# Tokenizer of a fused image-and-text network on eight cores: softmax without the key bias, division behind the pixel sums, inverse roots by Newton steps on VectorE

## The diff under test

The bias of the keys adds the same number to the 16 scores of a patch, which a softmax over them cancels, so `kb`, `t0`, `c0` and `s2` go. The exponentials are multiplied by `rp` without being divided; their sums are inverted beside that, spread over the channels by 8 small matmuls (`denominators`) and multiplied onto the pixel sums in `agb`. The bias of the values, which was added there, is projected once at the start and joined with `projb` into `pb`. The inverse root of the first pair (`rr`) is computed on VectorE from an integer start value and three Newton steps; that of the second pair stays on GpSimd. The second pair's pixels arrive in four transfers instead of one, and its four patch sums are all made on GpSimd, where VectorE made two. Steps 0 and 1 of the second pair's `queries` move out of the softmax into `values`; `back_deviations`, `output(0)` and `patches(1)` move; the counts of `keep_busy` change.

```diff
     weights(TOK_COLS, SEL_COLS, "w_sel")
-    sp.dma_start(xb[1][:, :], x[1]).then_inc(s["x_next"], 16)
+    for q in range(PARTS):
+        sp.dma_start(part_of(xb[1][:, :], q), part_of(x[1], q)).then_inc(s[f"x_next{q}"], 16)
...
 
-    def next_patches():
-
-        pl.wait_ge(s["x_next"], 16)
-        pixels = xb[1][:, 2048:4096].rearrange("p (a t) -> p a t", t=4)
-        pl.tensor_tensor(r1, pixels[:, :, 0:2], pixels[:, :, 2:4], ALU.add).then_inc(s["r1"], 1)
-        pl.wait_ge(s["r1"], 1)
-        pl.tensor_tensor(r2[:, :, :, :].rearrange("p a s w -> p (a s w)"), r1[:, :, 0], r1[:, :, 1], ALU.add).then_inc(s["r2"], 1)
-        pl.wait_ge(s["r2"], 1)
-        pl.tensor_tensor(r3[:, :, :, :], r2[:, :, 0:2], r2[:, :, 2:4], ALU.add).then_inc(s["r3"], 1)
-        pl.wait_ge(s["r3"], 1)
-        pl.tensor_tensor(rf[:, 128:256].rearrange("p (a w) -> p a w", w=16), r3[:, :, 0], r3[:, :, 1], ALU.add).then_inc(s["rf_pool"], 1)
+    def next_patches(q):
+
+        pl.wait_ge(s[f"x_next{q}"], 16)
+        pixels = part_of(xb[1][:, :], q).rearrange("p (a t) -> p a t", t=4)
+        pairs, at = r1[:, 0:256], slice(4 * (q % 2), 4 * (q % 2) + 4)
+        pl.tensor_tensor(pairs, pixels[:, :, 0:2], pixels[:, :, 2:4], ALU.add).then_inc(s["r1"], 1)
+        pl.wait_ge(s["r1"], q + 1)
+        pl.tensor_tensor(r2[:, at].rearrange("p a s w -> p (a s w)"), pairs[:, :, 0], pairs[:, :, 1], ALU.add).then_inc(s["r2"], 1)
+        pl.wait_ge(s["r2"], q + 1)
+        pl.tensor_tensor(r3[:, at], r2[:, at, 0:2], r2[:, at, 2:4], ALU.add).then_inc(s["r3"], 1)
+        pl.wait_ge(s["r3"], q + 1)
+        pl.tensor_tensor(rf[:, 64 * q:64 * q + 64].rearrange("p (a w) -> p a w", w=16), r3[:, at, 0], r3[:, at, 1], ALU.add)\
+            .then_inc(s["rf_pool"], 1)
...
 
     deviation(0)
-    spread_deviations(0)
     pl.wait_ge(s["rfT"], 1)
-    next_patches()
+    for q in range(PARTS):
+        next_patches(q)
     patch_sum(0, 0)
...
     pe.matmul(misc[:, 128:256], W("center"), wv0[:, :], start=True, stop=True)
-    pe.matmul(misc[:, 256:257], W("tk"), W("kvb"), start=True, stop=True)
     pe.matmul(misc[:, 257:258], W("tv"), W("kvb"), start=True, stop=True).then_inc(s["wcent"], 1)
-    zero_products(11)
+    zero_products(4)
+    pe.wait_ge(s["vbx"], 1)
+    pe.matmul(misc[:, 384:512], vbx[:, :], W("tproj"), start=True, stop=True).then_inc(s["pb_ps"], 1)
+    zero_products(6)
 
     def keep_busy(count, scores_read=0):
...
-            if m == 1 and c == 0:
-                patches(1)
         mm.then_inc(s["stat_mm"], 1)
 
     def stats_back(m):
         pe.wait_ge(s["stT"], m + 1)
         if m == 0:
...
-        if m == 1:
-            pe.wait_ge(s["rf_pool"], 1)
-        pe.wait_ge(s["rf"], (PARTS, PARTS + 2)[m])
+        pe.wait_ge(s[("rf", "rf_pool")[m]], PARTS)
         wait_for(pe, s["qx"], 2 * m)
...
             pe.wait_ge(s["e_val"], NT)
-        keep_busy((6, 14)[n], n + 1)
-        pe.wait_ge(s["rp"], n + 1)
+        if n == PAIRS - 1:
+            keep_busy(14, n + 1)
         pe.wait_ge(s["agb"], n + 1)
         pe.wait_ge(s["w_rest"], 16)
-        if n < PAIRS - 1:
-            pe.wait_ge(s["st"], n + 2)
         for j, w in enumerate(("tproj", "tprojs")):
             mm = pe.matmul(misc[:, 128 * j:128 * j + 128], agb[:, 128 * j:128 * j + 128], W(w), start=True, stop=True)
...
     def back_deviations(n):
-        pe.wait_ge(s["c0"], n + 1)
+        pe.wait_ge(s["st"], n + 1)
+        wait_for(pe, s["po"], n)
         for j in range(4):
             pe.wait_ge(s["rrep"], 4 * n + j + 1)
...
                 keys(n, pair)
-            if pair == HALF:
+            if pair == 3:
                 back_deviations(n)
...
                     mm = pe.matmul(sps[group:group + 32, :], W("sel", 128 * c + group, 32), tb[(pair - 1) % 2][side][:, :],
                                    start=(rows_of(c) == group), stop=(rows_of(c) > group))
                 mm.then_inc(s["s_ps"], 1)
-            if pair == 2:
-                pe.wait_ge(s["t0"], n + 1)
-                if n == 0:
-                    pe.wait_ge(s["st"], 1)
-                wait_for(pe, s["po"], n)
-                for p in range(HALF):
-                    for c in chunks(p):
-                        group = rows_of(c) // 32 * 32
-                        mm = pe.matmul(misc[group:group + 32, 0:32], W("sel", 128 * c + group, 32), t0[:, 32 * c:32 * c + 32],
-                                       start=(rows_of(c) == group), stop=(rows_of(c) > group))
-                mm.then_inc(s["c0_ps"], 1)
+
+    def denominators(n):
+
+        if n < PAIRS - 1:
+            pe.wait_ge(s["st"], n + 2)
+        else:
+            pe.wait_ge(s["e_rest"], 2)
+        pe.wait_ge(s["rz"], n + 1)
+        for c in range(CH):
+            mm = pe.matmul(misc[:, 256 + 32 * c:288 + 32 * c], W("selT", 128 * c, 128), rz[:, :], start=True, stop=True)
+        mm.then_inc(s["rz_ps"], 1)
+
     def values(n, last):
         for pair in range(HALF):
...
                 else:
                     stats_back(n + 1)
-                    keep_busy(4, n + 1)
+                keep_busy(0 if last else 4, n + 1)
                 pe.wait_ge(s["p2"], n + 1)
+            elif not last:
+                keep_busy(3, n + 1)
             for side, c in enumerate(chunks(pair)):
                 first = rows_of(c) // 32 * 32
...
                     pe.wait_ge(s["e_val"], 2)
                 pe.matmul(bps[side][:, :], Wr("selT", group, 128 * c, 128), p2[group, :], start=True, stop=True).then_inc(s["b_ps"], 1)
+            if pair == 2:
+                denominators(n)
             if not last and pair == 2:
                 transposed_queries(n + 1)
             if not last and pair == 3:
...
     stats(1)
+    patches(1)
     values(0, False)
     keys(1, 0)
+    output(0)
     keys(1, 1)
-    output(0)
     scores(1)
     values(1, True)
     output(1)
-    keep_busy(22)
+    keep_busy(12)
 
 @block.scalar
 def _(act):
     def squares(m, q):
-        act.wait_ge(s[f"x_in{q}"] if m == 0 else s["x_next"], 16)
+        act.wait_ge(s[f"x_{('in', 'next')[m]}{q}"], 16)
         wait_for(act, s["stat_mm"], m)
         act.activation(part_of(sq[:, :], q), part_of(xb[m][:, :], q), ACT.Square).then_inc(s["sq"], 1)
...
     def ratios(n):
-        act.wait_ge(s["c0_ps"], n + 1)
-        act.copy(c0[:, :, :], each(misc[:, 0:32], 32, 4)).then_inc(s["c0"], 1)
         act.wait_ge(s["rr"], n + 1)
         for j in range(4):
             act.copy(rrep[:, j].rearrange("p a b c -> p (a b) c"),
                           rr[:, j].rearrange("p a b -> p (a b)").unsqueeze(2).broadcast_to([128, 2 * CH, 8])).then_inc(s["rrep"], 1)
+
+    def inverse_deviations(n):
         act.wait_ge(s["rr_ps"], n + 1)
...
     means(0)
     queries(0)
     products(0)
+    ratios(0)
     squares(1, 0)
     squares(1, 1)
     squares(1, 2)
+    inverse_deviations(0)
     squares(1, 3)
-    ratios(0)
-    patches(1)
     exponentials(0)
     means(1)
-    act.wait_ge(s["r2"], 1)
+    patches(1)
+    act.wait_ge(s["r2"], PARTS)
     values(0, 0)
     values(0, 1)
...
     v.tensor_copy(wv[:, :], misc[:, 128:256])
-    v.tensor_copy(kb[:, :], misc[:, 256:257])
     v.tensor_copy(vb[:, :], misc[:, 257:258]).then_inc(s["wready"], 1)
     v.wait_ge(s["wready"], 1)
+    v.tensor_copy(vbx[:, :], vb[:, :].broadcast_to([128, 128])).then_inc(s["vbx"], 1)
+    v.wait_ge(s["pb_ps"], 1)
+    v.tensor_tensor(pb[:, :], misc[:, 384:448], W("projb"), ALU.add).then_inc(s["pb"], 1)
 
     def spreads(m, step):
         if step == 0:
...
             v.tensor_scalar(va[:, :, :, :], m2[:, :, :, :], 0.0, EPS, ALU.max, ALU.add).then_inc(s["vae"], 1)
+
+    def inverse_root():
+
+        x_, y_, u_ = (va[:, :, :, :].rearrange("p a b c -> p (a b c)"), rr[:, :, :, :].rearrange("p a b c -> p (a b c)"), nu[:, :])
+        v.wait_ge(s["vae"], 1)
+        v.tensor_scalar(ny[:, :].bitcast(mybir.dt.int32), x_.bitcast(mybir.dt.int32), -0.5, 1597463007.0, ALU.mult, ALU.add)\
+            .then_inc(s["newton"], 1)
+        for k in range(3):
+            v.wait_ge(s["newton"], 3 * k + 1)
+            v.tensor_tensor(nx[:, :], x_, ny[:, :], ALU.mult).then_inc(s["newton"], 1)
+            v.wait_ge(s["newton"], 3 * k + 2)
+            v.scalar_tensor_tensor(u_, nx[:, :], -0.5, ny[:, :], ALU.mult, ALU.mult).then_inc(s["newton"], 1)
+            v.wait_ge(s["newton"], 3 * k + 3)
+            v.scalar_tensor_tensor(y_ if k == 2 else ny[:, :], u_, 1.5, ny[:, :], ALU.add, ALU.mult).then_inc(s["rr" if k == 2 else "newton"], 1)
 
     def queries(m, step):
...
-                        W("projb").unsqueeze(1).unsqueeze(1).broadcast_to([128, 2, 2, 64]), ALU.add).then_inc(s["o_done"], 1)
-
-    def next_patches(q):
-        v.wait_ge(s["x_next"], 16)
-        v.tensor_reduce(rf[:, 64 * q:64 * q + 64].rearrange("p (a w) -> p a w", w=16), grid(part_of(xb[1][:, :], q)), AX_XY, ALU.add)\
-            .then_inc(s["rf"], 1)
```

(57 more changed lines are left out.)

## The program it belongs to

```python
x = features.reshape(b, c, h, s, w, s)                    # s = 4, h = w = 16, c = 64
reduce_feats = x.mean((3, 5)).reshape(b, c, hw).transpose(0, 2, 1)
unf = x.transpose(0, 1, 2, 4, 3, 5).reshape(b, c, hw, n).transpose(0, 2, 3, 1)   # n = 16 pixels
q = _ln(reduce_feats, ln_q_w, ln_q_b) @ Wq.T              # 8 heads of 8 channels
kv = _ln(unf, ln_kv_w, ln_kv_b) @ Wkv.T                   # _ln: (x - mu) * rsqrt(var + 1e-05) * w + b
k, v = (kv[0], kv[1])
attn = jax.nn.softmax(jnp.einsum('bhpd,bhpnd->bhpn', q * scale, k), axis=-1)
aggre = jnp.einsum('bhpn,bhpnd->bhpd', attn, v)
return reduce_feats + aggre @ proj_w.T + proj_b
```

## Baseline

| | before |
|---|---|
| median of 3 runs | 396.61 us (394.26 to 396.65) |
| execution in the profile, slowest core: span | 393.0 us (cores 388.1 to 393.0) |
| granted TensorE clock, median of die 0 and of die 1 | 0.977 and 0.970 |
| PE / DVE / ACT / POOL busy | 351.4 / 288.3 / 235.2 / 180.6 us |
| `t_rr` on POOL, 128x64, 2 times | 10,684 ns each |
| first matmul of the attention stage in that core | at 92.78 us |

### Its profile

How to read it: one execution, slowest core, us unless ns; L and a number is a source line. 1 busy time by engine, 2 the same in 40 slices (tenths; PEclk the granted TensorE clock), 3 DMA queues, 4 the chain that set the end, 5 groups by cost and what they waited for, 6 DMA issues and landing times. The chain is left out here.

```text
span 393.0 us, 7546 instructions; the slowest of 8 cores (388.1 to 393.0 us)
## 1 busy us (share of the span) xinstructions
PE 351.4 (89%) x2606; PEld 208.2 (53%) x2606; DVE 288.3 (73%) x659; ACT 235.2 (60%) x628; POOL 180.6 (46%) x198
## 2 busy tenths in 40 slices
PE   7789898997899999899998997999699799899994
PEld 3252233346767677567676774866446433444432
DVE  1767878884799899999998879998555453566332
ACT  1552322633799999899987986964404553437350
POOL 2096591260375447988798845995111100110000
PEclk9999959998999999999999998999989899999998
DMA  7993300580018302820173000000000007000800
GB/s 164 340 364 108 140 17 0 147 215 3 1 62 226 76 3 76 217 72 3 61 200 104 3 1 3 3 0 3 0 1 2 0 3 161 1 2 3 182 2 20
DMA packets 12874, 29.31 MB, mean 75 GB/s; under 512 B 3460, under 2 KB 9636, under 8 KB 12324
## 3 DMA queue, kind: packets, MB, share of 16 engines
q1 hardware_dynamic: 12836, 28.83, 26.3%
HBM read 23.66 MB, written 5.16 MB: 73 GB/s over the span
## 5 line engine op out<-in xcount | busy, mean ns | idle before, releaser
L1258 ACT ACTIVATE a_e<-a_s,a_nmx 128x384 f32<-128x384 f32 x192 | 110.3, 593 | 19.7 <-DVE a_nmx L1361 18.9
L1361 DVE TENSOR_REDUCE a_nmx<-a_s 128x1 f32<-128x384 f32 x192 | 96.4, 549 | 14.2 <-PE a_s L1085 13.9
L1095 PE MATMUL a_t<-w,a_e 128*128 128x128 f32 x576 | 79.7, 275 | 0.7 <-POOL a_e L1009 0.4
L1095 PEld LDWEIGHTS a_t<-w,a_e 128*128 128x128 f32 x576 | 68.3, 142 | 7.2 <-issue 1.3
L1009 POOL TENSOR_SCALAR a_e<-a_e,a_ratio 128x384 f32<-128x384 f32 x96 | 54.5, 586 | 36.3 <-DVE a_ratio L1371 35.8
L2009 ACT ACTIVATE k_gl<-k_l 128x768 f32<-128x768 f32 x36 | 27.7, 808 | 24.8 <-PE k_l L1933 24.7
L1258 ACT ACTIVATION_READ_ACCUMULATOR a_e<-a_s,a_nmx 128x1 f32 x192 | 41.6, 217 | 0.0
L1085 PE MATMUL a_s<-a_ke,a_qe 96*128 96x384 bf16 x96 | 26.7, 333 | 6.2 <-ACT a_e L1258 5.5
L1933 PE MATMUL k_l<-k_hTr,w 64*128 64x384 f32 x144 | 30.3, 534 | 1.3 <-DVE f_shared L2041 0.5
L1085 PE MATMUL a_s<-n_ke,n_qe 96*128 96x384 bf16 x96 | 25.8, 331 | 4.1 <-SPq L975 2.2
L1264 ACT COPY a_dt<-a_t 128x384 f32<-128x384 f32 x48 | 23.4, 488 | 10.1 <-PE a_t L1095 9.7
(11 more groups left out here) (394 smaller groups left out, 666.3 us busy)
## 6 DMA issues: line engine op xcount, KB each, us to landing
w<-pack_dram SPq DMA_DIRECT2D x1, 3478.0 KB, 28.2
n_scratch<-n_parts SPq DMA_DIRECT2D x12, 288.0 KB, 2.7
k_wb<-k_gates SPq DMA_DIRECT2D x8, 384.0 KB, 6.7
n_qe<-n_scratch SPq DMA_DIRECT2D x12, 192.0 KB, 3.7
n_ke<-n_scratch SPq DMA_DIRECT2D x12, 192.0 KB, 3.9
a_qe<-n_scratch SPq DMA_DIRECT2D x12, 192.0 KB, 3.5
a_ke<-n_scratch SPq DMA_DIRECT2D x12, 192.0 KB, 4.3
x_r<-x_dram SPq DMA_DIRECT2D x4, 512.0 KB, 10.4
```

What stands on the lines that cost most here:

```text
L1095: mm = pe.matmul(t_ps[at % 2][:, 128 * j:128 * j + 128], E[at % RING][:, m, 128 * j:128 * j + 128], W("ident"), start=(m == 0), stop=(m == ...
L1258: act.activation(E[at % RING][:, m, :], s_ps[u % 2][:, m, 0:L], ACT.Exp, bias=nmx[:, u % 4, m:m + 1], accum_out=z[n % 2][:, u, m:m + 1]).t ...
L1361: v.tensor_reduce(nmx[:, u % 4, m:m + 1], s_ps[u % 2][:, m, 0:L], AX_X, ALU.max, negate=True).then_inc(s["mx"], 1)
```

## Measured

The edit cost 3.2% of the run time.

| | before | after |
|---|---|---|
| median | 396.65 us (5 runs, 394.26 to 397.48) | 409.43 us (5 runs, 408.81 to 418.36) |
| ratio to before | | 1.0321, 95% interval 1.0286 to 1.0356 |
| execution in the profile | spans 388.1 to 393.0 us | 408.81 us, spans 395.6 to 407.0 us |
| granted clock, median of die 0 and die 1 | 0.977, 0.970 | 0.951, 0.952 |
| first matmul of the attention stage, median of 8 cores (range) | 91.0 us (87.4 to 92.8) | 103.5 us (97.0 to 106.9) |

What follows compares the result with a forecast made beforehand. The tokenizer was taken to bound the kernel, paced by VectorE and, at low clock, TensorE. Gains of 2.0 us (clock falls) or 4.5 us (holds), plus about 0.5 us, were taken as 4.2 us: 392.4 us, range 387.5 to 396.5 us.

Steps and rivals of the forecast that it cites:

- The first pair's weights are spread 1.7 us earlier: Tokenizer, first pair: softmax about 2.8 us shorter on VectorE and patch sums gone, so weights spread about 1.7 us earlier.
- GpSimd's patch sums take 10 us and are ready in time: Second pair: GpSimd's four patch sums, estimated at 10 us, should be ready as TensorE ends the statistics.
- The clock falls as before, or holds: TensorE's granted clock in the tokenizer: gain of 2.0 us if it falls as before, 4.5 us if it holds.
- strongest way to the other side: Longer `values` and removed transposes idle TensorE; its clock falls earlier and longer, some 5 us; 399 us with late patch sums.
- The moved query steps take most of the 1.7 us back: First pair's `values`: moved query steps give VectorE about 1.4 us more, taking back most of the 1.7 us.
- In the second pair the shorter softmax brings nothing: Second pair: no gain, as TensorE's attention projections run until 74.6 us and the weights are spread right behind them.
- The wait of 1.63 us for the first output goes: At `output(0)`, moved earlier: the wait of 1.63 us is taken away.
- Ten fewer idle transposes give about 0.5 us at the end: End of the tokenizer: ten fewer idle transposes give about 0.5 us.

## Review

### Why the prediction was wrong

The prediction was 392.4 us, between 387.5 and 396.5; it came out at 409.4. Two things together made the loss, each shown by taking it away. GpSimd's patch sums ran beside VectorE's Newton steps and held them up: with the sums started behind those steps the kernel took 1.008 of before, against 1.032 for the change. And the matmuls that spread the inverse sums over the channels (the denominators) took time on TensorE and were followed by half clock: without them the kernel took 1.011. With both edits it took 0.994. Where these matmuls were left out, the division was too; with it back on VectorE and the sums moved, the complete kernel also took 0.994.

- *The first pair's weights are spread 1.7 us earlier, with VectorE relieved of two patch sums of 1.2 us and a shorter softmax.* This is the step that failed first: they were spread 4.0 us later (first at 45.2 us, median of 8 cores, before at 41.2). The sum had no term for the Newton steps that VectorE took on, nor for what GpSimd's work beside them does. GpSimd's patch sums moved from behind a power of 10.6 us, at 31.3 us, to 21.1 us, right on top of ten small VectorE operations, nine of them with two SBUF inputs. Those took 0.37 to 0.99 us each instead of 0.23, 6.6 us in all instead of 2.5; the three operations ahead of them were held up too (1.26, 0.72 and 0.56 us instead of 0.54, 0.42 and 0.42), and the first scores came at 30.2 us instead of 26.2. TensorE idled 1.35 us for the queries and 2.04 us for the first scores, where before it was 0.20 and 1.19, and its granted clock was at half behind each (about 25 to 29 and 31.5 to 35 us): 0.83 between 15 and 35 us on that core, against 1.00 on all eight with the sums moved. The Trainium skill, page "SBUF — State Buffer", section "Who interferes with whom", says that a VectorE instruction with two SBUF inputs contends with a GpSimd instruction that reads SBUF, and that the one that comes second is blocked until the first is done. The trace agrees: the ends lie 0.07 to 0.09 us apart.
- *GpSimd's patch sums take 10 us and are ready in time.* Right: 21.07 to 31.80 us, read by TensorE at 43.1 us. They had slack enough to begin behind the Newton steps.
- *The denominators.* The prediction had no term for them, the second step that failed. The trace shows them in each pair as 16 matmuls of only 32 columns, each with a weight load of 128, and they take 1.97 us at full clock. In the second pair their time is one part; the larger is the clock behind them. There it fell on six of eight cores of the kernel after (0.50 to 0.63 between 92 and 100 us), on two of eight with the patch sums moved, and on none with them taken out, ahead of the attention stage. From the softmax of that pair to its output it took 20.6 us without them, 21.8 with them where the clock held, 26.2 to 27.1 where it fell. With 16 transposes of 128 columns in their place, also 1.97 us, it fell on none either, and the time was 1.018 of before. So in the second pair the time they take costs 1.2 us and the half clock behind them, where it comes, some four times that. They aren't the only thing that brings such a fall: in the kernel before with only the Newton steps and the four GpSimd patch sums, which has no such matmuls, the clock was at half from about 88 to 91 us on one core of eight, and that stretch took 22.2 us. In the first pair the clock fell with and without them, and from the first to the fourth product with the values it took 13.8 to 17.2 us with them, 12.9 to 13.8 us without.
- *The clock falls as before, or holds.* The prediction took these as the two cases. What came is nearest to its strongest way to the other side, an earlier and longer fall, which it priced at 5 us and gave 0.07. It named longer `values` and removed transposes as the cause; the measured causes of the loss were the two above, and with both taken away the kernel with the same removed transposes was faster than before.
- *The moved query steps take most of the 1.7 us back.* The direction holds where the overlap and the denominators are taken away, both sizes were too small: with both edits the weights were spread 3.0 us earlier than before (38.2 against 41.2 us). In that kernel, or with the division put back, the first product with the values came at 38.5 to 41.0 us, before at 41.2 to 43.9, and from there to the fourth took 12.8 to 13.8 us instead of 9.3 to 11.4: about 2.4 us were taken back with both edits, by the medians, more than the 1.4 us of the moved steps. The clock fell in this stretch on all eight cores, in the kernel before on five.
- *In the second pair the shorter softmax brings nothing, since TensorE is the later one.* Right. In the kernel after, the spreading of the weights still stood back to back with the projections, at 81.03 us, where these end. With the division back in front of it, the kernel was as fast (0.9939) as without any division (0.9941).
- *The wait of 1.63 us for the first output goes.* Right: in the kernel after that operation starts with no wait.
- *Ten fewer idle transposes give about 0.5 us at the end.* Sized too small. From the last output of the tokenizer to the first matmul of the attention stage it took 4.4 to 4.5 us before, and 3.3 us on all eight cores of the kernel with the patch sums moved: 1.1 to 1.2 us.

What the change was good for is what is left with the two costs gone, 0.6% (interval of the complete kernel 0.3 to 1.0%), 2.4 us, where the prediction had 4.2.

### What to carry to other kernels

When work moves between VectorE and GpSimd, lay both timelines side by side first: here small VectorE operations with two SBUF inputs, beside adds on GpSimd, lasted until GpSimd's operation ended (0.37 to 0.99 us instead of 0.23). If the GpSimd work has slack, one wait behind the critical VectorE chain can settle it; here it won back 2.4%. And when a change puts small matmuls on TensorE, price their time and look at the granted clock behind them: here 1.2 us and, on the cores where it fell, 4.4 to 5.3 us. A multiplication on VectorE that had slack was free, while the matmuls that replaced it were not.

### What the runs showed of the hardware

- Two-input VectorE operations of 64 elements (0.22 to 0.23 us alone) lasted until 0.07 to 0.09 us behind the GpSimd operation that began ahead of them, up to 0.99 us. A VectorE multiplication with one input in PSUM beside the same patch sums kept its time: two took 1.27 us at 30.18 us, and 1.29 us at 35.35 us with GpSimd idle.
- GpSimd's power didn't hold VectorE up in that way. In the kernel before it ran from 20.75 to 31.31 us, and two-input VectorE operations of 256 elements took 0.42 us at 21.39 and at 21.85 us. By the Trainium skill, page "SBUF — State Buffer", section "Who interferes with whom", whoever issues first gets the shared port pair for the whole instruction, which would have blocked them to the power's end; the trace doesn't agree, and the measurement decides.
- TensorE's granted clock went from 2.4 to 1.2 GHz within or right behind 16 matmuls of 32 columns on six of eight cores, with TensorE busy for nearly all of that time (11.86 of the 12 us between 80 and 92 us on the slowest core; a core on which it held had 11.86 too). 16 transposes of 128 columns and the same length at that place left it at 2.4 GHz on all eight.
- One overlap costs differently in different kernels: 0.9% on the kernel before, 2.4% on the kernel after. In the second it delayed the first scores by 5.1 us instead of 4.1, and the clock fell late in the second pair on six cores, on two with the overlap taken away; how much each of these makes wasn't measured.
